# Tile groups that turn over at slot nine, and a dispatch in a round's first two slots

## The edit

The first tile starts in slot 6 of round 5. From there on tile 0 of a group runs in slots 9 to 11 of a round and tiles 1 to 3 in slots 0 to 8 of the next; one tile is chosen alone in round 4, and rounds 5 to 17 choose four each. The last round runs tiles in its first nine slots alone. So the rounds hold 53 tiles (2 in round 5, 48 in rounds 6 to 17, 3 in round 18), and 18 are left behind them. The split of the weights begins four slots later. Places and slots of batch i-3 are worked out in slots 0 and 1, and GpSimd dispatches them ahead of its two roots; selection, router and projections change slots on VectorE. Left out here are the edits in which only a tile's number or a semaphore's count follows from this.

```diff
-FIRST_ROUND = 6
-GROUPS_IN_ROUNDS = ROUNDS - FIRST_ROUND
-REST = MOE_TILES - GROUP * GROUPS_IN_ROUNDS
+FIRST_ROUND = 5
+EARLY_ROUNDS = 6
+TILE_SLOT, GROUP_SLOT = 6, 9
+GROUPS_IN_ROUNDS = ROUNDS - 1 - FIRST_ROUND
+REST = MOE_TILES - 1 - GROUP * GROUPS_IN_ROUNDS
...
-SPLIT_FIRST = 12
+SPLIT_FIRST = 16
...
-        def runs_tiles(group):
-            return not isinstance(group, int) or group >= 0
+        def from_group(m, first):
+            return not isinstance(m, int) or m >= first
+
+        def nth_tile(m, n):
+
+            return GROUP * m + n + 1
+
+        def uses(m, n):
+
+            return m + 1 if n == GROUP - 1 else m
+
+        def tile_at(i, m, p):
+
+            if p >= GROUP_SLOT:
+                return None if last_round(i) or not from_group(m, 0) else (m, 0)
+            if from_group(m, 1) or (m == 0 and p >= TILE_SLOT):
+                return m - 1, 1 + p // 3
+            return None
 
         def rest_groups(eng, group_):
 
-            with eng.Fori(GROUPS_IN_ROUNDS, MOE_TILES // GROUP) as m:
...
@@ -361,56 +379,61 @@
             def load_down(m, n, table):
 
                 expert = sp.value_load(table, min_val=0, max_val=EXPERTS - 1)
-                wait(sp, s_out_ps, GROUP * m + n - 1)
+                wait(sp, s_out_ps, nth_tile(m, n) - 1)
                 sp.dma_start(down_w[:, n % 2, :], down[bass.ds(expert, 1), :, :].rearrange("e p n -> p (e n)")
                              ).then_inc(s_down[n % 2], 16)
...
-                    for n in range(GROUP - 1):
-                        load_rows(m, n + 1, chosen(0, par, n + 1))
-                        load_down(m, n, chosen(1, par, n))
+                if from_group(m, 1):
+                    load_rows(m - 1, 2, chosen(0, other, 2))
+                    load_down(m - 1, 1, chosen(1, other, 1))
+                    load_rows(m - 1, 3, chosen(0, other, 3))
+                    load_down(m - 1, 2, chosen(1, other, 2))
                 if has(i, 2):
                     wait(sp, s_x1, i - 1)
-                    if runs_tiles(m):
-                        sp.wait_ge(s_sel, 2 * (m + 2))
+                    if from_group(m, 0):
+                        sp.wait_ge(s_sel, 2 * m + 4)
                     sp.dma_start(residual[bass.ds((i - 2) * SEQ, SEQ), :].rearrange("(t p) d -> p t d", p=P),
                                  rows(x1[:, par, :])).then_inc(s_x1_saved[par], 16)
-                if (runs_tiles(m) or m == -1) and not last_round(i):
-
-                    if not runs_tiles(m):
-                        sp.wait_ge(s_sel, 2)
-                    row = sp.value_load(chosen(0, 1 - par, 0), min_val=0, max_val=DUMMY_ROW)
-                    for q in range(2):
-                        done = pair if par == 1 and q == 0 else pair - 1
-                        sp.wait_ge(s_sent[q], SENT * done)
-                    rows_from(row, m + 1, 0)
-                if runs_tiles(m):
-                    load_down(m, GROUP - 1, chosen(1, par, GROUP - 1))
+                if isinstance(m, int) and m == -1:
+                    sp.wait_ge(s_sel, 2)
+                    load_rows(m, 3, chosen(0, par, 3), (par, pair))
+                    load_down(m, 3, chosen(1, par, 3))
+                if from_group(m, 0):
+                    if last_round(i):
+                        sp.wait_ge(s_sel, 2 * (m + 2))
+                        sp.wait_ge(s_pad_sent, 16 * (EXPERTS + 1))
+                        load_rows(m, 0, rest_tiles[0:1, 0, 0:1], (par, pair))
+                    else:
+                        load_rows(m, 0, chosen(0, par, 0), (par, pair))
+                    if from_group(m, 1):
+                        load_down(m - 1, 3, chosen(1, other, 3))
+                    if not last_round(i):
+                        load_rows(m, 1, chosen(0, par, 1))
+                        load_down(m, 0, chosen(1, par, 0))
 
             rounds(sp, round_)
 
-
-            sp.wait_ge(s_sel, 2 * (GROUPS_IN_ROUNDS + 1))
-            for q in range(2):
-                sp.wait_ge(s_sent[q], SENT * (BATCHES // 2))
-            sp.wait_ge(s_pad_sent, 16 * (EXPERTS + 1))
-            load_rows(GROUPS_IN_ROUNDS, 0, rest_tiles[0:1, 0, 0:1])
 
             def group_(m, tiles):
                 for n in range(tiles):
                     at = GROUP * (m - GROUPS_IN_ROUNDS) + n
-                    if isinstance(m, int) and GROUP * m + n + 1 >= MOE_TILES:
+                    if isinstance(m, int) and nth_tile(m, n) + 1 >= MOE_TILES:
                         pass
                     elif n < GROUP - 1:
                         load_rows(m, n + 1, rest_tiles[0:1, 0, bass.ds(at + 1, 1)])
...
             def round_(i, par, m, pair):
-                tiles = runs_tiles(m)
-                if tiles and not (isinstance(m, int) and m == 0):
-                    send_back(m - 1, 2)
+                tiles = from_group(m, 1)
+                if tiles:
+                    send_back(m - 2, 3)
+                if has(i, 3):
+                    dispatch(i - 3, 1 - par)
                 if last_round(i):
-                    dispatch(i - 3, 1 - par)
                     send_padding()
                 if has(i, 2):
                     root(1, i - 2)
-                if tiles and not (isinstance(m, int) and m == 0):
-                    send_back(m - 1, 3)
+                if tiles:
+                    send_back(m - 1, 0)
                 if has(i, 2):
                     root(2, i - 2)
-                if has(i, 3) and not last_round(i):
-                    dispatch(i - 3, 1 - par)
                 if tiles:
-                    send_back(m, 0)
-                    send_back(m, 1)
+                    send_back(m - 1, 1)
                 if has(i, 2):
                     second_copy(i - 2, par)
+                if tiles and not last_round(i):
+                    send_back(m - 1, 2)
                 if has(i, -1):
                     root(0, i + 1)
                 if isinstance(i, int) and i < 3:
...
-                    if runs_tiles(m):
-                        tile_third(m, p // 3, p % 3)
+                    tile = tile_at(i, m, p)
+                    if tile is not None:
+                        tile_third(*tile, p % 3)
+                    if p == 0 and has(i, 3):
+                        act.wait_ge(s_gap, i - 2)
+                        act.activation(gap_exp[:, :], gap[:, :], ACT.Exp).then_inc(s_gexp, 1)
...
-                    if p == 9 and has(i, 2):
+                    if p == 8 and has(i, 2):
...
@@ -806,6 +827,8 @@
                             pe.wait_ge(c_rt, (i - 3) * RT_LINKS + 1)
                         else:
                             wait(pe, s_pT, i - 1)
+                    elif has(i, 3):
+                        pe.wait_ge(s_placed, i - 2)
                     else:
                         wait(pe, s_y, i - 1)
                     for t in range(ROW_TILES):
@@ -813,10 +836,10 @@
                                          q_sb[:, other, p * SEQ + t * P:p * SEQ + (t + 1) * P],
                                          k_sb[:, other, p * SEQ:(p + 1) * SEQ], start=True, stop=True)
                     last.then_inc(s_s_ps, 1)
-                if p == (0 if last_round(i) else 2) and has(i, 3):
+                if p == 0 and has(i, 3):
                     pe.wait_ge(s_count, i - 2)
-                    if has(i, 1):
-                        wait(pe, s_s, 2 * i)
+                    if has(i, 2):
+                        wait(pe, s_y, i - 1)
                     for t in range(ROW_TILES):
                         dst = ps_place[:, t * EXPERTS:(t + 1) * EXPERTS]
                         pe.matmul(dst, before[:, :], mask[:, t, :], start=True, stop=False)
@@ -840,8 +863,6 @@
                         wait(pe, s_s, 2 * i - 1)
                     if p == 5 and has(i, 1):
                         wait(pe, s_s, 2 * i)
-                    if p == 5 and has(i, 3):
-                        wait(pe, s_placed, i - 2)
                     for h in range(HEADS):
...
@@ -898,19 +919,21 @@
                     last.then_inc(s_lg_ps, 1)
 
...
-                if isinstance(m, int) and m == 0:
-                    pe.wait_ge(s_lo, SPLIT_UNITS)
-                    pe.wait_ge(s_sel, 2)
                 for p in range(12):
-                    n, k = p // 3, p % 3
-                    if not tiles:
+                    tile = tile_at(i, m, p)
+                    if tile is None:
                         attention_part(i, par, p)
                         split_part(i, p)
                         continue
-                    if k == 0:
-                        first = expert_of(chosen_tiles[0:1, par, 1, n:n + 1])
-                    tile_third(m, n, k, first, lambda: attention_part(i, par, p))
+                    if p % 3 == 0:
+                        if isinstance(m, int) and m == 0 and p == TILE_SLOT:
+                            pe.wait_ge(s_lo, SPLIT_UNITS)
+                            pe.wait_ge(s_sel, 2)
+                        at = par if p == GROUP_SLOT else 1 - par
```

(123 more changed lines are left out.)

3 lines of the change are left out of this document (removed).

## The program it belongs to

```python
def _L0_attn_ref(base, Wq, bq, Wk, bk, Wv, bv, Wo, bo):
    q = relu(base @ Wq.T + bq)          # k, v the same way, H = 2 heads of 128
    attn = jax.nn.softmax(jnp.einsum('bhqd,bhkd->bhqk', q, k) * scale, axis=-1)
    y = jnp.einsum('bhqk,bhkd->bhqd', attn, v)
    return relu(y.transpose(0, 2, 1, 3).reshape(b, s, d) @ Wo.T + bo)

def _L0_ffn_ref(x, router_w, gate_w, up_w, down_w):   # E, K, F = 8, 2, 688
    top_v, top_i = jax.lax.top_k(xf @ router_w.T, K)
    probs = jax.nn.softmax(top_v.astype(jnp.float32), axis=-1)
    combine = jnp.sum(jax.nn.one_hot(top_i, E) * probs[..., None], axis=1)
    g = jnp.einsum('th,efh->etf', xf, gate_w)
    u = jnp.einsum('th,efh->etf', xf, up_w)
    y = jnp.einsum('etf,ehf->eth', jax.nn.silu(g) * u, down_w)
    return jnp.einsum('te,eth->th', combine, y)

x = x + layernorm(attn(layernorm(x)))
x = x + layernorm(ffn(layernorm(x)))
```

## The kernel as it stood

| | |
|---|---|
| median of 3 runs | 743.5 us (743.01 to 743.53) |
| profiled execution, its own time | 744.77 us |
| span of its trace | 743.0 us |
| granted clock of TensorE, mean | 0.928 |
| busy: PE, DVE, ACT, POOL | 84%, 62%, 49%, 35% |

### Profiler output for the unedited kernel

One profiled execution on the slowest core, in us unless ns is written; L12 is line 12 of the kernel. 1 busy time (PEld: TensorE's weight loads), 2 busy tenths in 40 slices (PEclk: granted clock), 3 DMA queues, 4 the chain that ended last, 5 costly groups with the idle time before them and its releaser, 6 DMA issues.

```text
span 743.0 us, 15999 instructions
## 1 busy us (share of the span) xinstructions
PE 623.5 (84%) x3628; PEld 412.3 (55%) x3629; DVE 462.4 (62%) x1840; ACT 362.9 (49%) x1024; POOL 263.0 (35%) x420
## 2 busy tenths in 40 slices
PE   2878763599999999999999999999879999999100
PEld 1434431367667676666767666666546666666100
DVE  3689889777877877878787876846311111111394
ACT  3666454455564646556464564545424333433044
POOL 5122332242534434253342433424621111111296
PEclk9989896699999999999999999999989999999655
DMA  7988010245444453544435344443534344344883
GB/s 220 307 254 235 29 37 11 80 129 164 143 142 154 136 156 105 163 142 156 145 124 173 110 143 147 146 154 118 175 123 146 114 149 148 115 149 157 319 324 141
DMA packets 73165, 112.93 MB, mean 152 GB/s; under 512 B 39053, under 2 KB 52623, under 8 KB 73120
## 3 DMA queue, kind: packets, MB, share of 16 engines
q1 hardware_dynamic: 63024, 82.23, 34.1%
q0 software_dynamic: 10096, 30.17, 12.7%
HBM read 93.80 MB, written 20.46 MB: 154 GB/s over the span
## 4 chain that ended last, share of the span: by engine, by line
PE 64%; DVE 13%; ACT 7%; issue 6%; DMA 4%; POOL 3%; SPq 1%; POOLq 0%; ACTq 0%; DVEq 0%
PE bank L729 28%; PE bank L752 22%; PE bank L739 6%; DVE gu_w L1208 2%; PE bank L785 2%; ACT L603 2%; DMA gu_w<-in_gate_up_dram 2%; ACT work L653 1%; DVE tail_stats L1236 1%; PE bank L866 1%; DVE gu_w L1232 1%; ACT gated_hidden L603 1%; POOL dispatched L533 1%; POOL dispatched L503 1%; DMA gu_w<-expert_out 1%
## 5 line engine op out<-in xcount | busy, mean ns | idle before, releaser
L729 PE MATMUL bank<-gu_w,xT_buf 128*128 x1278 | 286.1, 360 | 8.7 <-DMA xT_buf<-dispatched 8.3
L752 PE MATMUL bank<-down_w,hT 128*128 128x256 f32 (+2 forms) x852 | 225.1, 387 | 5.8 <-issue 3.6
L1133 DVE TENSOR_TENSOR gated_hidden<-gated_hidden,bank 128x230 f32<-128x230 f32 (+1 forms) x213 | 83.4, 392 | 194.3 <-ACT gated_hidden L603 179.3
L603 ACT ACTIVATE gated_hidden<-bank 128x230 f32<-128x230 f32 (+1 forms) x213 | 77.5, 364 | 251.2 <-PE bank L729 246.1
L729 PEld LDWEIGHTS bank<-gu_w,xT_buf 128*128 128x128 bf16 x1278 | 124.6, 97 | 124.4 <-issue 12.4
L752 PEld LDWEIGHTS bank<-down_w,hT 128*128 128x128 f32 (+2 forms) x852 | 146.3, 192 | 21.4 <-issue 5.1
L493 POOL TENSOR_TENSOR pace<-half 128x1 bf16<-128x1 bf16 x103 | 22.4, 217 | 233.6 <-ACT y_buf L618 222.9
L739 PE MATMUL bank<-identf,gated_hidden 128*128 128x128 f32 (+2 forms) x426 | 82.0, 274 | 5.5 <-DVE gated_hidden L1133 5.5
L739 PEld LDWEIGHTS bank<-identf,gated_hidden 128*128 128x128 f32 (+2 forms) x426 | 56.8, 136 | 40.8 <-DVE gated_hidden L1133 10.3
L524 POOL DMA_INDIRECT expert_out<-y_buf,meta x71 | 71.8, 1011 | 13.9 <-POOL pace L493 6.4
L515 POOL TENSOR_TENSOR ln_var<-ln_mv,eps 128x2 bf16<-128x2 bf16 x48 | 9.2, 192 | 184.7 <-DVE ln_mv L959 184.7
(11 more groups left out here) (157 smaller groups left out, 784.6 us busy)
## 6 DMA issues: line engine op xcount, KB each, us to landing
down_w<-in_down_dram SPq DMA_DIRECT2D x71, 768.0 KB
gu_w<-in_gate_up_dram POOLq DMA_DIRECT2D x8, 1376.0 KB, 11.9
gu_w<-expert_out SPq DMA_DIRECT2D x16, 512.0 KB, 10.2
gu_w<-in_gate_up_dram POOLq DMA_DIRECT2D x8, 688.0 KB, 14.6
work<-in_base_dram SPq DMA_DIRECT2D x32, 128.0 KB, 3.5
out_dram<-gu_w SPq DMA_DIRECT2D x8, 512.0 KB, 2.6
xT_buf<-dispatched SPq DMA_TRANSPOSE x142
residual<-work SPq DMA_DIRECT2D x16, 128.0 KB, 1.8
```

The costliest lines, as they stand in the source:

```text
L603: act.activation(gated[:, k, 0:w], ps_gu[k][:, 0:w], ACT.Silu).then_inc(s_gated, 1)
L729: last = pe.matmul(ps_gu[k][:, 0:w], xT_buf[:, n, q // PARTS, :], gu_w[:, bass.ds(first + q, 1), THIRD_AT[k]:THIRD_AT[k] + w] .rearrange(" ...
L752: last = pe.matmul(ps_out, hT[0:size, k, q, :], down_w[0:size, n % 2, at:at + DIM], start=(k == 0 and q == 0), stop=(k == 2 and q == 1))
L1133: dve.tensor_tensor(hidden[:, k, 0:w], gated[:, k, 0:w], ps_gu[k][:, w:2 * w], ALU.mult).then_inc(s_h, 1)
```

## Forecast, written ahead of the run

TensorE was taken to bound the kernel from round 6 on. The terms -13.5 + 3.5 + 6.8 + 1.5 gave -1.7 us, with perhaps -1.5 us more; predicted 740.5 us, range 732 to 750.

## Measured

Change in run time: +0.59%.

The changed kernel took 749.3 us (746.8 to 751.0, 4 runs) against 743.5 us (743.0 to 744.2, 4 runs) for the kernel before: a ratio of 1.0059, 95% interval 1.0031 to 1.0087, so it is slower by 0.6%. The profiled execution took 746.8 us, with a span of 745.0 us, and is the fastest of the four: its trace shows 2.0 us of the 5.8 us that the medians differ by.

What follows compares the result with a forecast made beforehand.

Steps and rivals of the forecast that it cites:

- TensorE bounds the kernel from round 6 on, and round 5 has room for two tiles: Rounds 5 and 6: TensorE busy nine tenths of nearly every slice from round 6; two tiles inside round 5 worth 13.5 us.
- the 3.5: Start of round 6: 3.5 us later, from VectorE about 3.2, GpSimd perhaps 2, against about 4 gained in round 1.
- a gain of 1.5 us: Slots 4 and 5 of most rounds: VectorE is relieved where TensorE waits 0.46 us, perhaps -1.5 us more.
- The last round's padding makes TensorE idle 6.8 us more: End of the rounds: 9 slots instead of 12 bridge the padding, 6.8 us more idle on top of 2.9 us.
- 1.5 us go to the half clock and late weights: After the pause behind the rounds: first product at half clock, down weights behind the rows, 1.5 us.
- The strongest way to slower: A group's first rows, loaded in slot 6, needed in slot 9: 1 us late in twelve rounds gives 752 us; slower 0.30.
- GpSimd's new order costs 2 us in the early rounds: Early rounds: GpSimd dispatches ahead of the root that the residual sum needs, perhaps 2 us more.

## Afterwards

### Why the prediction was wrong

The main cause of the slowdown is one load that kept its place in a queue while its deadline moved forward. The down weights of a group's last tile are issued behind the rows of the next group's first tile. Those rows wait for the selection, and their issue takes 2.4 us more, so the 768 KB go out 21 to 23.5 us into a round and need 4.4 us to land. Before, they were asked for in slot 0 of the next round (in round 10 they went out at 28.7 us and were asked for at 34.2 us). The change runs the tile three slots earlier, and slot 9 asks for them 27 us into round 7 and already 23 us into round 17, where there is less attention between the slots. With that load alone moved ahead of the wait for the selection, the changed kernel took 738.5 us instead of 749.5, beside a kernel before that took 745.5 and 745.4 us: 11.0 us, more than the whole slowdown of 5.8 us, and enough to put it 1.0% below the kernel before. The old kernel lost about 4.0 us to the same load once, at the start of its last round, so about 7 us of the 11.0 came with the change (an estimate from one profile of it). Two other edits won less: 6.1 us with the padding stores taken out of the last round, where the old kernel had a wait behind the padding too, and 4.9 us without the change's extra table loads on ScalarE.

- **TensorE bounds the kernel from round 6 on, and round 5 has room for two tiles.** Right: two tiles ran in round 5, and slot 0 of round 6 came at 141.7 us instead of 138.4. That is 3.3 us later, where 3.5 were predicted. The nearness is luck. The parts given for the 3.5 don't make it: six multiplies on VectorE and the second half of a selection are 2.4 + 1.5 = 3.9 us and not 3.2, and with 2 us for GpSimd and 4 us gained in round 1 the sum is 1.9. The reason was half missed, too: the first tile no longer waited for rows, but TensorE was idle for 9.8 us, and the tile started 1.1 us after VectorE had ended the last subtraction of the weights' split, on which tiles wait, at 126.6 us.
- **Nothing happens in rounds 6 to 17 beyond a gain of 1.5 us.** This is the step that failed. The prediction read which work the change moves on VectorE and GpSimd and named the first rows of a group as the risk. Those rows came in time nearly always (0.5 us of waiting between 140 and 560 us). It didn't follow the queue of loads one entry further, to the down weights behind them. From the start of round 7 to the start of round 16 the changed kernel took 295.3 us in its profile where the kernel before took 289.1; with the load moved it took 291.5. In slot 9 of round 17 one third took 9.1 us, 6.9 more than the same third in the kernel before: a wait of 4.3 us and then products at half clock (2.04 us for a down product that took 1.03 to 1.11 us at full clock). With the load moved it took 2.6 us. The gain itself was small: TensorE's short waits for the hidden values went from 5.5 to 4.4 us, and 1.0 us of waiting for the softmax is new.
- **The last round's padding makes TensorE idle 6.8 us more, and 1.5 us go to the half clock and late weights.** The wait was there and its cause too: with the padding rows written in round 1 and not in the last round, the two thirds at the end of the rounds took 5.8 us instead of 14.2. Mis-sized was what it adds. The prediction took the kernel before's 2.9 us there as a wait for the same rows, on top of which the rest would come. It was another wait, for the rows of a tile inside the last round whose buffer comes free behind the padding; with its half clock and 1.5 us more for the down weights behind these rows it cost 7.3 us over two thirds, and the change is rid of it, while the new one cost 9.7 us. So the padding's part in the difference is 2.4 us, where 8.3 were predicted. A wait of 2.1 us at the start of the last round and its half clock, 4.0 us together, also went and weren't in the sum. That wait was for the very load that the change then made late in many rounds.
- **The strongest way to slower: the next group's first rows come 1 us late in twelve rounds, 752 us.** It had the right place (slot 9) and the right kind of cause (a load behind the selection), but the wrong load: the rows and not what stands behind them. That 752 us is near the measured 749.3 us is luck.
- **GpSimd's new order costs 2 us in the early rounds.** Neither there nor in the full rounds did it show: with the root ahead of the dispatch again on GpSimd the kernel took 748.5 us against 749.5, which is within the runs' spread; its first tile began 0.9 us earlier in one profile.
- **ScalarE wasn't in the sum at all.** The change splits one pair of exponentials, so that ScalarE changes its function table four times in a full round instead of twice; 11 more loads stand ahead of the Silu, as many ahead of the exponentials, and its busy time rose from 362.9 to 390.2 us. With the exponential in slot 0 taken as a Silu (which changes the experts' weights) the kernel took 744.6 us, 4.9 us less. The Trainium skill, "ScalarE: Activation LUTs", section "What ACT_TABLE_LOAD costs", gives about 1283 ns for a load, and the trace agrees (1.28 us); the further 1380 ns of draining that it states did not show as idle time: in round 10 the load began 0.02 us after the instruction before it had ended, and the exponential 0.01 us after the load. How much of the 4.9 us is the selection coming 0.8 us earlier, and with it the down weights, stays open.

With both edits at once, the load moved and the padding written in round 1, the kernel took 731.0 us, 1.9% below the kernel before. That isn't what the early tiles alone are worth. The kernel before loses 7.3 us to its padding and 4.0 us to its own late down load in its profile, and these two edits weren't tried on it. By an estimate from that profile it would come to about 734 us, and the early tiles would be worth about 3 us. The changed kernel's times spread widely (747.0 to 755.3 us in ten runs, against 737.9 to 739.1 in five with the load moved). Two of its profiles differ in where the load is late: 1.2 us in round 7 and 4.3 us in round 17 in the one, 2.3 and 2.2 us in the other. That this makes the spread isn't shown.

### What to carry to other kernels

When a change moves work forward, list every load in the queue, with its issue time and its landing, against when it is wanted now; one whose place didn't change may be the first to be late. Here such a load had cost 4.0 us once before the change, and after it 11.0 us could be won by moving it. A wait in the profile of before has to be put down to the instruction that waits (here the slot and its buffer) before it is carried over to a new schedule. And when two functions of ScalarE that shared a stretch are moved apart, count the table loads again. Last, when an edit that repairs the changed kernel would also help the old one, its time says little of the change until it is tried on both.

### What the hardware showed that I hadn't expected

- The row load of a tile, 64 KB by two transposing DMAs, holds its issuing queue for 2.4 us (1.13 us for one DMA in the median of 142), against 0.35 us for the plain load of 768 KB behind it. In that queue the small load is the dear one.
- Eight plain stores of 128 rows each, added in round 1, where the weights are loading, came with a later first tile (first Silu at 134.5 and 135.0 us in two profiles, against 129.3 to 132.5 in five without them). What they delay is likely the loads of the input, for which VectorE waited 6.2 and 6.4 us in these two, against 3.1 to 4.0 us in the five.
- A wait of 1.2 us left the clock at full speed (the next group of gate and up products took 1.33 us, and the granted clock between 200 and 206 us was 1.00). After 4.3 us of idling the group took 2.51 us, a ratio of 1.9: the lower of the two levels, 1.2 instead of 2.4 GHz, for part of a stretch whose mean granted clock was 0.62 (529 to 535 us). The old kernel's wait of 2.1 us at the start of its last round was followed by 2.51 us as well.
